# A post-norm attention and mixture-of-experts layer on eight cores: the weight stream paced to its end, one state sum fewer, the expert weights in PSUM

**Profiler page.** One profiled execution on the slowest core, in us unless ns is written; L12 is line 12 of the kernel. 1 busy time (PEld: TensorE's weight loads), 2 busy tenths in 40 slices (PEclk: granted clock), 3 DMA queues, 4 the chain that ended last, 5 costly groups with the idle time before them and its releaser, 6 DMA issues.

```text
span 75.7 us, 2138 instructions; the slowest of 8 cores (74.1 to 75.7 us)
## 1 busy us (share of the span) xinstructions
PE 68.9 (91%) x646; PEld 64.2 (85%) x646; DVE 58.4 (77%) x141; ACT 43.9 (58%) x92; POOL 44.5 (59%) x58
## 2 busy tenths in 40 slices
PE   4999999999999919989999999999999999999900
PEld 1369977889999819979999999999999999999800
DVE  3526898634998988999997674999999899988570
ACT  4206774238796086399108384888998554448130
POOL 4932650399999997089992937599999910000000
PEclk9999999999999999999999999999999999999998
DMA  0648997975999999999900000000000000000002
GB/s 0 206 119 195 309 297 148 330 187 168 273 317 284 260 344 315 364 302 299 383 35 0 4 0 0 9 0 0 0 0 0 4 9 0 0 0 0 0 0 69
DMA packets 4042, 9.89 MB, mean 131 GB/s; under 512 B 448, under 2 KB 832, under 8 KB 4032
## 3 DMA queue, kind: packets, MB, share of 16 engines
q1 hardware_dynamic: 3888, 9.70, 42.5%
q10 hardware_dynamic: 144, 0.07, 0.3%
HBM read 9.64 MB, written 0.13 MB: 129 GB/s over the span
## 4 chain that ended last, share of the span: by engine, by line
PE 54%; DMA 31%; issue 3%; ACT 2%; DVE 2%; SPq 2%; ACTq 0%; DVEq 0%
DMA raw<-w_units 27%; PE bank L888 12%; PE bank L839 10%; PE bank L840 10%; PE bank L843 10%; PE bank L880 4%; DMA in_a<-a_in 4%; PE bank L881 4%; PE bank L882 4%; SPq L243 2%; ACT sil L411 2%; DVE bns L663 1%; DVE mv L665 1%; PE bank L936 1%; DVE cen L669 0%
## 5 line engine op out<-in xcount | busy, mean ns | idle before, releaser
L312 POOL TENSOR_TENSOR wl<-raw,wh 128x512 fp32r<-128x512 f32 x21 | 26.9, 1282 | 11.5 <-ACT wh L366 6.5
L839 PE MATMUL bank<-x1h,wh 128*128 128x256 f32 x83 | 24.0, 289 | 1.7 <-ACT sil L411 1.7
L843 PE MATMUL bank<-x1l,wh 128*128 128x256 f32 x83 | 23.4, 282 | 0.0
L840 PE MATMUL bank<-x1h,wl 128*128 128x256 f32 x83 | 23.3, 281 | 0.0
L411 ACT ACTIVATE sil<-bank 128x512 f32<-128x512 f32 x22 | 13.0, 596 | 11.4 <-PE bank L843 11.2
L839 PEld LDWEIGHTS bank<-x1h,wh 128*128 128x128 f32 x83 | 15.7, 189 | 2.1 <-issue 2.1
L840 PEld LDWEIGHTS bank<-x1h,wl 128*128 128x128 f32 x83 | 15.6, 188 | 0.0
L843 PEld LDWEIGHTS bank<-x1l,wh 128*128 128x128 f32 x83 | 15.6, 188 | 0.0
L548 DVE TENSOR_TENSOR bank<-bank,sil 128x512 f32<-128x512 f32 x14 | 9.8, 696 | 3.1 <-ACT sil L411 2.9
L366 ACT ACTIVATE wh<-raw 128x512 fp32r<-128x512 f32 x16 | 10.1, 634 | 2.9 <-DMA raw<-w_units 2.9
L888 PE MATMUL bank<-raw,hid 128*128 128x128 f32 x80 | 9.9, 275 | 0.0
(11 more groups left out here) (149 smaller groups left out, 108.1 us busy)
## 6 DMA issues: line engine op xcount, KB each, us to landing
raw<-w_units SPq DMA_DIRECT2D x23, 384.0 KB, 10.2
in_a<-a_in SPq DMA_DIRECT2D x1, 259.0 KB, 3.0
in_b<-b_in SPq DMA_DIRECT2D x1, 256.0 KB, 3.2
in_router<-router_in SPq DMA_DIRECT2D x1, 64.0 KB, 3.6
out<-yo SPq DMA_DIRECT2D x1, 64.0 KB, 1.6
out<-yo ACTq DMA_DIRECT2D x1, 64.0 KB, 1.6
```

Of the source, the lines that this page charges most:

```text
L312: G.tensor_tensor(wl[:, u % W_SLOTS, :], raw[:, u, 0:GU], wh[:, u % W_SLOTS, :].bitcast(f32), ALU.subtract).then_inc(s_wl, 1)
L839: mm(own, big, x1h[:, :], start=True, stop=False, skip_group_check=True)
L840: mm(own, small, x1h[:, :], start=False, stop=False, skip_group_check=True)
L843: last = mm(own, big, x1l[:, :], start=False, stop=True, skip_group_check=True)
```

**Old kernel.**

- times of three executions: 77.22, 77.01 and 81.4 us
- time of the profiled execution: 77.22 us, its span on the slowest core (core 1) 75.7 us
- spans of cores 0 to 7: 74.1, 75.7, 74.5, 75.2, 75.2, 74.4, 75.0, 74.9 us
- granted TensorE clock: 0.991 to 1.000 of full speed
- TensorE busy, 20.4 to 28.0 us, core 1: 6.11 of 7.60 us
- TensorE busy, 33.0 to 71.4 us, core 1: 38.40 of 38.40 us
- GpSimd busy, 20.4 to 28.0 us, core 1: 7.30 of 7.60 us
- longest wait of TensorE behind 14 us, core 1: 1.5 us, for a SiLU of ScalarE (L411)
- longest wait of ScalarE for a weight transfer, core 1: 2.1 us
- moved by DMA in 4.2 to 15.4 and 20.4 to 28.0 us, core 1: 229 and 300 GB/s

**Reference program.**

```python
q, k = (elu(q) + 1) * 8 ** -0.5, elu(k) + 1
num = causal(q k^T) v + q S        # S: sum of k v^T of the chunks before
den = causal(q k^T).sum + q Z      # Z: sum of k of the chunks before
x = layernorm(x + (num / den) @ W_out.T)
scores = sigmoid(x @ gate_w.T); choice = scores + gate_bias
# the 4 best of 8 groups (sum of the 2 best in each), then the 8 best experts
rw = scatter(scores[top8] / (scores[top8].sum() + 1e-20) * 2.5)
routed = sum_e rw[:, e] * ((silu(x @ Wg[e].T) * (x @ Wu[e].T)) @ Wd[e].T)
out = layernorm(x + routed + shared_mlp(x))
```

**Patch.**

- `PACED` goes from 8 to 23: every unit from 3 on is issued only when the unit three places ahead has landed.
- The high part of unit 3 is made by ScalarE (behind `rd`, ahead of the squares) in place of GpSimd, and GpSimd waits for the low part of the tokens (`x1l`) before it starts on unit 5.
- The third state is not added up: the second sum is applied to 128 columns and the third own state to the last 64 of them, and the centre product of tile 0 stands ahead of them.
- The product of the output weights and `centre` moves from ahead of the scores to behind the states of the tokens before, into another bank, with a copy of its own by ScalarE; the copy of the keys becomes 384 columns wide.
- `left` and `wt` of the routing are in PSUM in place of SBUF, and the memset of the constant column stands in the routing.

```diff
-ACT_EARLY = (2,)
-POOL_UPPER = (3, 4, 5, 6, 7)
+ACT_EARLY = (2, 3)
+POOL_UPPER = (4, 5, 6, 7)
-IN_FLIGHT, PACED = 3, 8
+IN_FLIGHT, PACED = 3, UNITS
...
-        kwb = bank[:, 0, :]
+        kwb, wocb = bank[:, 0, P:4 * P], bank[:, 1, 2 * P:3 * P]
+        left, wt = bank[:, 1, 3 * P:4 * P], bank[:, 1, 0:TILES * (NE + 1)]
...
-            pool.wait_ge(s_sma, 3)
+            pool.wait_ge(s_sma, 2)
             for u in POOL_UPPER:
+                if u == POOL_UPPER[1]:
+                    pool.wait_ge(s_x1l, TILES)
                 upper_weights(u)
                 lower_weights(u)
...
             allowed(1)
+            act.wait_ge(s_wocp, 1)
+            S.activation(woc[:, :], wocb, ACT.Copy).then_inc(s_woc, 1)
...
             S.activation(rd[:, :], lnd[:, :], ACT.Exp, scale=-1.0).then_inc(s_rd, 1)
+            split(3)
...
-            for n in (1, 2):
-                dve.wait_ge(s_sma, n)
-                V.tensor_tensor(sma[:, n, :], own_states[:, n, :], sma[:, n - 1, :], ALU.add).then_inc(s_sma, 1)
+            dve.wait_ge(s_sma, 1)
+            V.tensor_tensor(sma[:, 1, :], own_states[:, 1, :], sma[:, 0, :], ALU.add).then_inc(s_sma, 1)
...
-                last = V.match_replace(left[:, t, :], top[:, t, :], choice[:, t, :], NONE)
+                last = V.match_replace(left[:, NE * t:NE * t + NE], top[:, t, :], choice[:, t, :], NONE)
...
-            step(V.scalar_tensor_tensor(wt[:, :, 0:NE], left[:, :, :], NONE, s1[:, :, :], ALU.is_equal, ALU.mult))
+            weights = wt.rearrange("p (t e) -> p t e", t=TILES)
+            V.memset(weights[:, :, NE:NE + 1], 2e-20).then_inc(s_gtake, 1)
+            step(V.scalar_tensor_tensor(weights[:, :, 0:NE], left.rearrange("p (t e) -> p t e", t=TILES), NONE,
+                                        s1[:, :, :], ALU.is_equal, ALU.mult))
...
-            pe.wait_ge(s_made, MADE["centre"])
             pe.wait_ge(s_fk, 1)
-            mm(kwb[:, 0:P], wo, centre[:, :], start=True, stop=True, skip_group_check=True)
...
             last.then_inc(s_st, 1)
+            pe.wait_ge(s_made, MADE["centre"])
+            mm(wocb, wo, centre[:, :], start=True, stop=True, skip_group_check=True).then_inc(s_wocp, 1)
...
             pe.wait_ge(s_prod, 1)
+            pe.wait_ge(s_woc, 1)
             mm(denb, bown[:, :], prod[:, :], start=True, stop=True, skip_group_check=True).then_inc(s_den, 1)
...
-            carried(0, sm0[:, :])
+            carried(0, sm0[:, :], 0, 1)
             pe.wait_ge(s_sma, 1)
-            carried(1, sma[:, 0, :]).then_inc(s_num, 1)
-            pe.wait_ge(s_sma, 2)
-            carried(2, sma[:, 1, :])
-            pe.wait_ge(s_sma, 3)
-            carried(3, sma[:, 2, :]).then_inc(s_num, 1)
+            carried(0, sma[:, 0, :], 1, 2).then_inc(s_num, 1)
             pe.wait_ge(s_lnd, 1)
             residual(0)
+            pe.wait_ge(s_sma, 2)
+            carried(1, sma[:, 1, :], 0, 2)
+            carried(1, own_states[:, 2, :], 1, 2).then_inc(s_num, 1)
             output(0)
```

More of the change, by code:

```diff
@@ L119, in build @@
         gs, gtop, gtake, gleft = (sb(n, [P, TILES, GROUPS]) for n in ("gs", "gtop", "gtake", "gleft"))
-        choice, left = (sb(n, [P, TILES, NE]) for n in ("choice", "left"))
+        choice = sb("choice", [P, TILES, NE])
         top = sb("top", [P, TILES, TOPK])
-        wt = sb("wt", [P, TILES, NE + 1])
         wsum = sb("wsum", [P, 2, TILES])
@@ L149, in build @@
         cum, prod = early("cum", [P, OWN]), early("prod", [P, OWN])
-        kw = early("kw", [P, 4, P])
-        woc = kw[:, 0, :]
+        kw, woc = early("kw", [P, CHUNKS - 1, P]), early("woc", [P, P])
         sm0, own_states = early("sm0", [P, E]), early("own_states", [P, 3, E])
-        sma = early("sma", [P, 3, E])
+        sma = early("sma", [P, 2, E])
         lnd, rd = early("lnd", [P, OWN]), early("rd", [P, OWN])
@@ L201, in build @@
         s_own, s_cen = sem("s_own"), sem("s_cen")
+        s_wocp, s_woc = sem("s_wocp"), sem("s_woc")
         s_att_a, s_att_v = sem("s_att_a"), sem("s_att_v")
@@ L452, in _ @@
             V.memset(gtake[:, :, TOPG:GROUPS], -NONE).then_inc(s_gtake, 1)
-            V.memset(wt[:, :, NE:NE + 1], 2e-20).then_inc(s_gtake, 1)
             V.memset(ones[:, :], 1.0).then_inc(s_set, 1)
@@ L590, in _ @@
             after(3)
-            dve.wait_ge(s_gtake, 2)
+            dve.wait_ge(s_gtake, 1)
             for t in range(TILES):
@@ L614, in _ @@
             dve.wait_ge(s_s1, 1)
-            step(V.scalar_tensor_tensor(wt[:, :, 0:NE], left[:, :, :], NONE, s1[:, :, :], ALU.is_equal, ALU.mult))
+            weights = wt.rearrange("p (t e) -> p t e", t=TILES)
+            V.memset(weights[:, :, NE:NE + 1], 2e-20).then_inc(s_gtake, 1)
+            step(V.scalar_tensor_tensor(weights[:, :, 0:NE], left.rearrange("p (t e) -> p t e", t=TILES), NONE,
+                                        s1[:, :, :], ALU.is_equal, ALU.mult))
             after(9)
-            step(V.tensor_reduce(wsum[:, 0, :], wt[:, :, :], AX.X, ALU.add))
+            dve.wait_ge(s_gtake, 2)
+            step(V.tensor_reduce(wsum[:, 0, :], weights, AX.X, ALU.add))
             after(10)
@@ L621, in _ @@
             for t in range(TILES):
-                V.tensor_scalar(rwd[:, t], wt[:, t, 0:NE].unsqueeze(2).to_broadcast([P, NE, RPC]),
+                V.tensor_scalar(rwd[:, t], weights[:, t, 0:NE].unsqueeze(2).to_broadcast([P, NE, RPC]),
                                 wsum[:, 1, t:t + 1], RSCALE, ALU.mult, ALU.mult).then_inc(s_rw, 1)
@@ L729, in _ @@
             for c in range(CHUNKS - 1):
-                last = transpose(kwb[:, P + P * c:2 * P + P * c], fkd[:, c].rearrange("p n k -> p (n k)"), ident[:, :])
+                last = transpose(kwb[:, P * c:P * c + P], fkd[:, c].rearrange("p n k -> p (n k)"), ident[:, :])
             last.then_inc(s_kt, 1)
@@ L745, in attended, with carried @@
                                att[:, g, c, r, :], start=False, stop=False, skip_group_check=True)
[L747 to L750, removed]
+            def carried(t, state, first, last):
+                lo, hi = HALF * first, HALF * last
+                return mm(numt[t][:, lo:hi], state, fq[:, P * t + lo:P * t + hi], start=False, stop=False,
+                          skip_group_check=True)
             def residual(t):
@@ L756, in output @@
                 pe.wait_ge(s_ao, t + 1)
-                mm(yb[t], woc, aot[:, t, :], start=False, stop=True, skip_group_check=True).then_inc(s_y, 1)
+                mm(yb[t], woc[:, :], aot[:, t, :], start=False, stop=True, skip_group_check=True).then_inc(s_y, 1)
             def variance(t):
@@ L774, in _ @@
             for c in range(CHUNKS - 1):
-                last = mm(partb[:, P * c:P * c + P], kw[:, 1 + c, :], vd[:, c, :], start=True, stop=True,
+                last = mm(partb[:, P * c:P * c + P], kw[:, c, :], vd[:, c, :], start=True, stop=True,
                           skip_group_check=True)
```

**After the run.** Faster: a run takes 1.5% less time than it did.

| | before | changed |
|---|---|---|
| median of 12 executions | 77.81 us | 76.32 us |
| ratio, with its 95% interval | | 0.9846 (0.9795 to 0.9897) |
| span of the slowest core, mean | 75.7 us (one execution) | 74.6 us (8 executions) |
| span of the median core, mean | 75.0 us (one execution) | 73.9 us (8 executions) |

The median for before is over more executions than the three shown ahead of the prediction.

What follows compares the result with a forecast made beforehand. The prediction took weight unit 10's landing on the slowest core as the bound, with VectorE's routing bounding the other cores. 1.2 us from pacing plus 0.1 to 0.2, some 1.4 us off 77.22, gave 75.8 us, between 74.8 and 77.1.

Steps and rivals of the forecast that it cites:

- the sum: Whole kernel: 1.2 us from pacing plus 0.1 to 0.2 us, some 1.4 us off 77.22 us, giving 75.8 us.
- Pacing would bring unit 10 in 1.2 us earlier: Weight stream, slowest core: with three units per 5.0 us, unit 10 lands at 25.4 us, 1.2 us earlier.
- The slowest core is the one to count on: Kernel end: unit 10, landing at 26.64 us on the slowest core, sets the end; TensorE stands still 1.5 us.
- The routing bound: VectorE routing, cores not waiting for unit 10: core 0 waits 0.9 and 0.3 us; falls about as much as the slowest core.
- the step of 1.23 us beside a busy GpSimd: VectorE routing: this step should take about 0.5 us from PSUM.
- The attention shorter by half of 0.69 us and 0.2 us: Attention: one sum and a product ahead of the scores go; mostly hidden by unit 10's wait, adding perhaps 0.1 us.
- The rival in which the paced rate is too low for eight cores: Weight stream: 5.8 us per three units, unit 10 at 27.0 us, time 78.0 us; chance of slower 0.08.

**Why the prediction was right, and where it was not.**

The forecast was 75.8 us between 74.8 and 77.1, with "within 2 per cent" the likeliest; the time is 76.32 us, at 0.9846 (0.9795 to 0.9897) of before. The size was near, and that was in part luck. Of the 1.4 us in the sum 1.2 us were to come from pacing on the slowest core, and pacing moved nothing clear of noise; a second part, the shorter attention, moved nothing either. What moved was the bound that the forecast had set beside the sum, the routing on the other cores. Measured again, the same kernel had a median of 77.03 us and 0.9958 (0.9913 to 1.0004) of its before.

**The main cause.** As far as the runs show a cause, the time fell because VectorE's routing became shorter, and with it every core that does not wait for a weight transfer. With `left` and `wt` in PSUM, the step that makes `wt` (the weights of the chosen experts) takes 0.30 us in place of 1.25 us and the pair that makes `rwd` (the scaled expert weights) 0.61 us in place of 1.06 us, and TensorE no longer waits 0.8 to 0.9 us for them. The second fastest of the eight cores stands here for one that waits for no weight transfer. With this part put into the kernel before and nothing else, it went from 74.76 to 73.50 us; with the whole change it is at 73.69 us. With the pacing put in alone it stayed at 74.75 us, and the time was at 0.9946 (0.9879 to 1.0012) and, repeated, at 1.0002 (0.9951 to 1.0053) of before. So the gain of a core that waits for no transfer is shown by experiment.

The time gets only a part of it, as it is set by the core whose transfers of units 8 to 10 come last. The kernel before with the short routing and the pacing had 0.9936 (0.9886 to 0.9986); beside the 1.0002 of pacing alone that is some 0.7 per cent for the routing, though the two intervals overlap. With the short routing alone, in three executions, the slowest core was at 76.63 us and no gain showed. In the first measurement of the change the slowest core ended 0.7 us behind the median core, and the gain was 1.5 per cent; measured again beside its parts it ended 1.0 us behind. So about half of the 1.5 per cent is shown to come from the routing, and the other half did not come again: the three later measurements with pacing and the routing in PSUM gave 0.9936 to 0.9958. The whole change with the routing put back into SBUF had 0.9921 (0.9881 to 0.9960); there the `wt` step started just before a GpSimd subtraction ended and took 0.29 us on seven of eight cores, so it is the wait that counts, and PSUM is one way to be rid of it.

**Pacing would bring unit 10 in 1.2 us earlier: this step failed.** The prediction took the 5.0 us of one transfer for the pace of three units (three transfers are on their way at a time) and had the transfer of weight unit 10, for which the slowest core waited, land at 25.4 us. In the trace of the changed kernel the rounds of the slowest core took 3.29, 6.45, 5.18 and 6.20 us, unit 9 alone landed at 25.4 us, and unit 10 at 26.3 us against 26.6 us on the slowest core before. That is 0.3 us and not 1.2 us. On that core unit 7 came at 20.8 us, near the 20.4 us expected, and unit 10 5.5 us behind it in place of 5.0 us. The seven other traces of kernels with pacing have their latest unit 10 at 26.0 to 27.3 us, on both sides of the 26.6 us before. One transfer was too few to take a pace from. The pacing also delays the cores that had been early (the earliest unit 10 went from 22.2 to 22.7 us, the last unit of all from 40.1 to 45.7 us), which TensorE did not have to wait for in the traces.

**The slowest core is the one to count on: half right.** The prediction read core 1 of one execution as the end of the kernel, and it is the core with late transfers that ends last. Which core has late transfers changes from one execution to the next, and so the term had to be the lateness of the latest of eight, over executions.

**The routing bound: right mechanism, too small.** The forecast said that the other cores are held by VectorE, that the step of 1.23 us beside a busy GpSimd would take 0.5 us from PSUM, and that this bound would fall by about as much as the slowest core. The step alone gives 0.7 us of that; only with the shorter attention, which brought nothing, does it come to 1.2 us. It took 0.30 us, and the making of `rwd`, which the sum didn't have, gave 0.45 us more. So the term was about 1.4 us on VectorE and 0.8 to 1.3 us in the span of the second fastest core, by measurement.

**The attention shorter by half of 0.69 us and 0.2 us: failed.** The forecast took half of the two sums of states, 0.69 us, and 0.2 of the 0.39 us of a product off the attention. With the change `aot`, the attention's output for the first tile, waits 0.39 us for TensorE, so that the sum taken away in front of it had been hiding a wait:

```profile
13.24 0.29 DVE L512 TENSOR_TENSOR sma<-own_states,sma 128x128 f32<-128x128 f32 x1
13.92 0.29 DVE L518 SCALAR_TENSOR_TENSOR aot<-rd,bank 128x128 f32<-128x128 f32 x1 [0.39 <-PE bank L756]
```

(VectorE's timeline of core 1, changed kernel.) From the first own sum at 12.84 us to `aot` it is 1.08 us; before it was 13.15 to 14.22 us, 1.07 us. Between the two tiles 0.07 us were gained, 0.67 against 0.74 us. Then `x1t`, the normalised tokens of the first tile, gives back 0.41 us, by its place in VectorE's list: with a dead memset put ahead of it, the distance from `rstd`, the reciprocal deviation that it needs, fell from 0.51 to 0.11 us. So from `aot` to the start of the routing it is 6.32 us on core 1, against 6.11 us before. The product taken from ahead of the scores brought nothing certain either: from `mq`, an early step of VectorE, to `aot` it is 8.02 against 8.11 us on core 1 and 8.17 against 8.02 us on core 7.

**The quiet GpSimd beside `x1l`.** With GpSimd waiting, the two steps that make the low part of the tokens took 1.52 us on core 5 and take 0.48 us, but the step behind them starts when ScalarE's tanh has ended, so the path gained nothing there; the forecast put nothing on it.

**The rival in which the paced rate is too low for eight cores** had rounds of 5.8 us, put unit 10 at 27.0 us and the time at 78.0 us. Its first half was near, with rounds of 5.2 to 6.5 us on the slowest core and unit 10 at 26.3 us; the time was not, since the latest unit 10 had come about as late before (26.6 us).

**What the Trainium skill says of the main cause.** SBUF — State Buffer, "Who interferes with whom": a VectorE instruction with two SBUF inputs contends with a GpSimd instruction that reads SBUF, as its second input comes through a read interface that both share, and one with at most one such input, outside certain modes, does not. The traces agree: `left` and `s1` both in SBUF gave 1.25 us where a GpSimd subtraction had just begun and 0.29 us where one was about to end; with `left` in PSUM it took 0.30 us beside the same subtractions. By the same section a step can enter a mode in which it needs the pair with one SBUF input as well; whether the 1.06 and 0.61 us of `rwd` are that, no run here shows.

What stays open: why the slowest core of the changed kernel was at 74.6 us in its first measurement and at 75.4 us in its second (74.95 and 75.44 us over all twelve executions of each), and what pacing is worth when the routing is short. Without it there are only two and three executions to compare, with the slowest core at 75.00 and 76.63 us against 74.6 to 75.5 us with it, and that settles nothing.

**What to carry to other kernels.**

A VectorE step that takes several times as long as its size asks for may be waiting for the GpSimd instruction beside it: compare where the two end on two cores, and put one of its SBUF inputs into PSUM, or start it where GpSimd's instruction is about to end, which holds only until one of the two lists moves. With eight cores, ask of each term which cores have it: here the time followed the core that was late by its transfers, and of the 0.8 us that the second fastest core gained in the second measurement, the slowest gained 0.3 us. Take the rate of a paced stream from several rounds on the slowest core, and look for what a removed step had been hiding before counting it as a gain.

**What the runs showed beside this.**

VectorE loses 0.41 us at one place in its list. In the kernel before with the routing in PSUM, which has one instruction fewer ahead, it is the second copy `yt`, 0.99 us behind the first in place of 0.58 us; with the whole change, one sum fewer still, it is `x1t`, one instruction further on and so at the same number in the list, the waits counted too; with a memset more, or with the old memset back, it isn't seen. All eight cores of each trace show it alike. The memset shows that it hangs on what stands ahead in the list; by what mechanism isn't shown.
